# Expert weights issued behind the scatter, the router's copies moved ahead of the first gate, and a second pair of split gate/up areas

### What is the reference?

```python
x = x + 0.5 * ffn(layernorm(x))
x = x + attention(layernorm(x))
x = x + 0.5 * ffn(layernorm(x))

# ffn, for x2 of 1024 x 512
shared_out = (silu(g_s) * u_s) @ shared_w_down.T        # g_s, u_s = split(x2 @ shared_w_gate_up.T)
probs = softmax(x2 @ gate_w.T)
topk_vals, topk_idx = top_k(probs, 2)                   # divided by their sum
out_e = (silu(g) * u) @ w_down[e].T                     # g, u = split(x2 @ w_gate_up[e].T)
return sum of the two chosen out_e, weighted + shared_out
```

### What does the change do?

Before the scatter of the first feed-forward, SyncE issues four experts instead of nine; the other twelve go out between the first tile loads and stores, in quarters of four, each quarter behind the arrival of an earlier one. The clear's arrival is awaited later. In the second feed-forward all sixteen are issued ahead of the scatter, in quarters, and the transfer of expert 13 also waits for the shared slot 3's products. The wait of ScalarE for a tile's weights goes by quarters in both. Shared gate/up pieces 1 and 3 are split into a second pair of areas, which lies over experts 13 and 14. ScalarE copies the first half's logits ahead of the first gate and the second half's behind it; the low half of slot 0 is made behind the choice of experts; GpSimd makes the low half of the first gate/up piece in both feed-forwards. Splits of later gate/up pieces stand ahead of the gate and the multiplication of their slot. Some combines and final additions are interleaved in another order.

```diff
--- before.py
+++ after.py
@@ -1,3 +1,4 @@
+import itertools
 from contextlib import ExitStack
 from collections import namedtuple
 
@@ -29,16 +30,19 @@
 
 TILES = (2 * TOK + NEXP * (P - 1)) // P
 WORDS = TILES // 4 + 1
-EARLY_TILES = 7
-LOADED_HALF = NEXP // 2 * 16
+EARLY_TILES = 9
+QUARTER = NEXP // 4
+LOADED_QUARTER = QUARTER * 16
+LOADED_ALL = NEXP * 16
 ROUNDED = 12582912.0
 DOWN_ORDER = (0, 1, 2, 3, 4, 6, 5, 7)
 DOWN_AT = {s: DOWN_ORDER.index(s) for s in DOWN_ORDER}
-EARLY = (1, 8)
 RING = 4
 GU = HC * 2 * INTER
 FRONT = 2 * INTER
 FW = GU + HID
+WGU_AT = 20 * GU
+HELD_BACK = WGU_AT // FW
 KV, G, D = 8, 4, 128
 ST = SEQ // P
 SCORE_SCALE = float(D) ** -0.5
@@ -111,6 +115,9 @@
 
 
         with ExitStack() as st:
+            with ExitStack() as sub:
+                sb("ahead_of_wgu", [P, WGU_AT], F32, sub)
+                wgu_odd = pair("wgu_odd", [P, HC, 2, INTER], sub)
             experts = sb("experts", [P, NEXP * FW], F32, st)
             xn = sb("xn", [P, TT, HID], F32, st)
             wgu = pair("wgu", [P, HC, 2, INTER], st)
@@ -251,6 +258,10 @@
 
             return ab[0 if s == SLOTS - 1 else s % 2]
 
+        def gate_weights(e):
+
+            return wgu_odd if e % 2 else wgu
+
         def down_weights(e):
 
             return wdn_late if e == NSH - 1 else wdn
@@ -272,7 +283,9 @@
             at = [(word >> 4 * k & NEXP - 1) * FW for k in range(RING + 2)]
             if not loads:
                 return at, None
-            return at, [((word >> 4 * k + 3 & 1) + 1) * LOADED_HALF for k in range(RING + 2)]
+            quarter = LOADED_QUARTER * (QUARTER - 1)
+            early = [(word >> 4 * (k - 1) if k else word << 4) & quarter for k in range(RING + 2)]
+            return at, [e + LOADED_QUARTER for e in early]
 
         def tile_steps(step):
 
@@ -432,41 +445,55 @@
                                  ).then_inc(once.cleared, 16)
 
                 def load_expert(e):
+                    if e == HELD_BACK:
+
+                        sp.wait_ge(ffn[n].u_mm, 4)
                     sp.dma_start(experts[:, e * FW:(e + 1) * FW], ffn_w[e]).then_inc(moe[n].weights, 16)
 
-                for e in range(NEXP // 2):
-
-                    if n == 0 and e == 4:
-                        load_shared(n, 2)
-                    load_expert(e)
+                def quarters_there(count):
+
+                    sp.wait_ge(moe[n].weights, count * LOADED_QUARTER)
+
+                def load_quarter(q):
+                    for e in range(QUARTER * q, QUARTER * q + QUARTER):
+                        load_expert(e)
+
+                load_quarter(0)
                 if n == 1:
-                    load_shared(n, 2)
-
-                sp.wait_ge(moe[n].weights, LOADED_HALF)
-                if n == 0:
-
-                    sp.wait_ge(once.cleared, 16)
-                for e in range(NEXP // 2, NEXP // 2 + EARLY[n]):
-                    load_expert(e)
+                    quarters_there(1)
+                    load_quarter(1)
+                load_shared(n, 2)
+                if n == 1:
+                    for q in (2, 3):
+                        quarters_there(q)
+                        load_quarter(q)
+
 
                 sp.wait_ge(route[n].scattered, 2 * TT * 16)
                 for k in range(4):
                     load_tile(n, 0, k)
-
-
-                left = range(NEXP // 2 + EARLY[n], NEXP)
-                for e in left[:1]:
-                    load_expert(e)
+                later = iter(range(QUARTER, NEXP) if n == 0 else ())
+
+                def load_later(count):
+                    for e in itertools.islice(later, count):
+                        load_expert(e)
+
+                if n == 0:
+                    quarters_there(1)
+                load_later(1)
                 load_tile(n, 1, 0)
-                for e in left[1:3]:
-                    load_expert(e)
+                load_later(2)
                 load_tile(n, 1, 1)
-                for e in left[3:]:
-                    load_expert(e)
+                load_later(1)
                 for k in range(4):
                     store_tile(n, 0, k)
                     if k < 2:
                         load_tile(n, 1, k + 2)
+                    if k % 2 == 0 and n == 0:
+                        if k == 0:
+                            sp.wait_ge(once.cleared, 16)
+                        quarters_there(2 + k // 2)
+                    load_later(2)
                 with sp.Fori(2, TILES // 4) as it:
                     for k in range(4):
                         load_tile(n, it, k)
@@ -535,8 +562,9 @@
             def low_gu(n, e):
 
                 pool.wait_ge(ffn[n].gu_hi, e + 1)
-                nc.gpsimd.tensor_tensor(wgu[1][:].rearrange("p c k i -> p (c k i)"), raw_w[e % 2][:, 0:GU],
-                                        wgu[0][:].bitcast(F32).rearrange("p c k i -> p (c k i)"),
+                w = gate_weights(e)
+                nc.gpsimd.tensor_tensor(w[1][:].rearrange("p c k i -> p (c k i)"), raw_w[e % 2][:, 0:GU],
+                                        w[0][:].bitcast(F32).rearrange("p c k i -> p (c k i)"),
                                         ALU.subtract).then_inc(ffn[n].gu_lo, 1)
 
             def low_dn(n, e):
@@ -570,8 +598,7 @@
                 tile_steps(step)
 
             def feed_forward(n):
-                if n == 1:
-                    low_gu(n, 0)
+                low_gu(n, 0)
 
 
                 pool.wait_ge(route[n].rows, 1)
@@ -684,11 +711,10 @@
                                          bank[norm_bank(n, t)][:].rearrange("p (c t) -> p c t", c=HC),
                                          ACT.Copy).then_inc(norm[n].hi, 1)
 
-            def router(n):
-                for b in range(BATCH):
-                    act.wait_ge(route[n].logits, b + 1)
-                    nc.scalar.activation(logT[b], bank[1 + 2 * b][0:2 * NEXP, :],
-                                         ACT.Copy).then_inc(route[n].out, 1)
+            def router(n, b):
+                act.wait_ge(route[n].logits, b + 1)
+                nc.scalar.activation(logT[b], bank[1 + 2 * b][0:2 * NEXP, :],
+                                     ACT.Copy).then_inc(route[n].out, 1)
 
             def weigh(n):
 
@@ -700,8 +726,11 @@
                 f = ffn[n]
                 act.wait_ge(raw_loaded[e % 2], 16 * (n * NSH // 2 + e // 2 + 1))
 
-                wait(act, f.u_mm, 2 * e)
-                nc.scalar.activation(wgu[0][:].rearrange("p c k i -> p (c k i)"), raw_w[e % 2][:, 0:GU],
+                wait(act, f.u_mm, 2 * (e - 1))
+                if e == NSH - 1:
+
+                    act.wait_ge(moe[n].y_mm, TILES)
+                nc.scalar.activation(gate_weights(e)[0][:].rearrange("p c k i -> p (c k i)"), raw_w[e % 2][:, 0:GU],
                                      ACT.Copy).then_inc(f.gu_hi, 1)
 
             def cut_dn(n, e):
@@ -727,9 +756,9 @@
 
             def shared(n, first, last):
                 for s in range(first, last):
-                    gate(n, s)
                     if s % 2 and s // 2 + 1 < NSH:
                         cut_gu(n, s // 2 + 1)
+                    gate(n, s)
                     if s == SLOTS - 3:
                         cut_dn(n, NSH - 1)
                     high(n, s)
@@ -760,7 +789,7 @@
                     nonlocal at, there
                     j, par = 4 * it + k, k % 2
                     if j <= TILES - 2:
-                        back(1 - par, at[k + 2], there[k + 2] if n == 0 and j < EARLY_TILES else 2 * LOADED_HALF)
+                        back(1 - par, at[k + 2], there[k + 2] if j < EARLY_TILES else LOADED_ALL)
                     if j <= TILES - 2:
                         turned(1 - par, j + 2)
                     if j >= 1:
@@ -779,7 +808,7 @@
 
                 act.wait_ge(route[n].table, 1)
                 at, there = places(act, 0, loads=True)
-                back(0, at[1], there[1] if n == 0 else 2 * LOADED_HALF)
+                back(0, at[1], there[1])
 
                 act.wait_ge(ffn[n].dn_lo, BEFORE // 2)
                 front(at[1])
@@ -936,8 +965,10 @@
                     scaled(2 * n, 1)
                 cut_dn(n, 0)
                 turned_norm(2 * n, 1)
-                shared(n, 0, 1)
-                router(n)
+                router(n, 0)
+                gate(n, 0)
+                router(n, 1)
+                high(n, 0)
                 shared(n, 1, 2)
                 weigh(n)
                 shared(n, 2, BEFORE)
@@ -1058,6 +1089,7 @@
                                                  idxf[:, :, m:m + 1].to_broadcast([P, TT, NEXP]), ALU.is_equal))
                 nc.vector.tensor_tensor(chosen[:], hot[:, 0], hot[:, 1], ALU.add).then_inc(s.chosen, 1)
                 nc.vector.tensor_tensor(below_top[:], top8[:, :, 1], top8[:, :, 0], ALU.subtract).then_inc(s.sub, 1)
+                low(n, 0)
                 return then
 
             def place(n, then):
@@ -1103,8 +1135,9 @@
             def low_gu(n, e):
 
```

(33 more changed lines are left out.)

### What does the profiler show before the change?

One profiled execution on the slowest core, in us unless ns is written; L12 is line 12 of the kernel. 1 busy time (PEld: TensorE's weight loads), 2 busy tenths in 40 slices (PEclk: granted clock), 3 DMA queues, 4 the chain that ended last, 5 costly groups with the idle time before them and its releaser, 6 DMA issues.

```text
span 1133.0 us, 22421 instructions
## 1 busy us (share of the span) xinstructions
PE 1094.1 (97%) x6584; PEld 944.8 (83%) x6584; DVE 798.5 (70%) x2139; ACT 640.1 (56%) x1737; POOL 541.2 (48%) x540
## 2 busy tenths in 40 slices
PE   8979999899999999999999999999999998999997
PEld 6867877689998988998898898898899986778775
DVE  6757868766666667667676676666766777668866
ACT  4347753565656556646555665655665655357750
POOL 1546648165337336426526533733642540456644
PEclk9999999999999999999999999999999999999999
DMA  9995566000200200100110020020010005955556
GB/s 353 409 351 194 190 208 200 40 1 1 94 2 1 93 0 0 51 41 0 37 56 0 0 93 0 0 93 0 0 37 1 1 1 216 375 184 175 185 166 206
DMA packets 38622, 114.85 MB, mean 101 GB/s; under 512 B 4384, under 2 KB 4384, under 8 KB 36512
## 3 DMA queue, kind: packets, MB, share of 16 engines
q1 hardware_dynamic: 33440, 97.30, 23.8%
q0 software_dynamic: 5120, 16.78, 4.3%
HBM read 79.20 MB, written 34.87 MB: 101 GB/s over the span
## 4 chain that ended last, share of the span: by engine, by line
PE 81%; DVE 6%; DMA 4%; ACT 3%; POOL 3%; issue 3%; SPq 0%; POOLq 0%; DVEq 0%; ACTq 0%
PE bank L1610 22%; PE bank L1649 13%; PE bank L1741 9%; PE bank L1682 8%; PE bank L1585 7%; PE bank L1623 6%; PE bank L1596 4%; PE bank L1499 3%; PE bank L1546 2%; POOL yg L593 1%; POOL x_rows L582 1%; PE bank L1518 1%; PE bank L1737 1%; PE bank L1678 1%; DMA xn<-x_rows 1%
## 5 line engine op out<-in xcount | busy, mean ns | idle before, releaser
L611 POOL TENSOR_TENSOR scores<-scores,pinv 128x512 f32<-128x512 f32 (+3 forms) x256 | 180.2, 735 | 205.3 <-DVE pinv L1317 205.3
L1216 DVE TENSOR_TENSOR pT_lo<-bank,pT_hi 128x512 fp32r<-128x512 f32 (+2 forms) x192 | 101.0, 554 | 92.7 <-ACT pT_hi L849 92.5
L554 POOL TENSOR_TENSOR tback_lo<-experts,tback_hi 128x768 fp32r<-128x768 f32 x62 | 114.3, 1845 | 67.1 <-ACT tback_hi L756 67.1
L878 ACT ACTIVATE scores<-scores,nmax 128x512 f32<-128x512 f32 (+3 forms) x256 | 140.5, 561 | 0.0
L1281 DVE CUSTOM_DVE_ANT_0 scores<-bank,causal 128x512 f32<-128x512 f32 (+3 forms) x256 | 112.2, 485 | 1.4 <-issue 0.4
L849 ACT ACTIVATE pT_hi<-bank 128x512 fp32r<-128x512 f32 (+2 forms) x192 | 87.1, 489 | 41.6 <-PE bank L1623 41.5
L1610 PE MATMUL bank<-xnT_hi,wqs_hi 128*128 128x512 f32 x256 | 102.7, 401 | 0.6 <-DVE vv_lo L1220 0.6
L1610 PE MATMUL bank<-xnT_lo,wqs_hi 128*128 128x512 f32 x256 | 101.3, 396 | 0.0
L1610 PE MATMUL bank<-xnT_hi,wqs_lo 128*128 128x512 f32 x256 | 101.2, 395 | 0.0
L1623 PE MATMUL bank<-ident,scores 128*128 128x128 f32 x640 | 90.9, 273 | 2.7 <-DVE pT_lo L1216 2.4
L1623 PEld LDWEIGHTS bank<-ident,scores 128*128 128x128 f32 x640 | 75.5, 141 | 11.8 <-DVE pT_lo L1216 2.6
(11 more groups left out here) (242 smaller groups left out, 3495.5 us busy)
## 6 DMA issues: line engine op xcount, KB each, us to landing
experts<-in_ffn_w SPq DMA_DIRECT2D x32, 768.0 KB, 11.2
xn<-x_rows SPq DMA_DIRECT2D x62, 256.0 KB, 2.8
y_rows<-xn SPq DMA_DIRECT2D x62, 256.0 KB, 2.0
raw_q<-in_wq SPq DMA_DIRECT2D x8, 1024.0 KB, 5.4
raw_d<-in_wd SPq DMA_DIRECT2D x8, 1024.0 KB, 4.7
x_rows<-experts SPq DMA_DIRECT2D x1, 7936.0 KB, 30.1
raw_w<-in_ffn_w SPq DMA_DIRECT2D x8, 768.0 KB, 6.5
raw_kv<-in_wkv SPq DMA_DIRECT2D x8, 512.0 KB, 3.3
```

Of the source, the lines that this page charges most:

```text
L554: nc.gpsimd.tensor_tensor(tback[par][1][:], experts[:, bass.ds(at + FRONT, GU - FRONT)], tback[par][0][:].bitcast(F32), ALU.subtract).then ...
L611: nc.gpsimd.tensor_tensor(s, s, pinv[k % 2][:, i:i + 1].to_broadcast([P, P * (i + 1)]), ALU.mult).then_inc(att.normed, 1)
L878: nc.scalar.activation(s, s, ACT.Exp, bias=nmax[par][:, i:i + 1], scale=-1.0, accum_out=psumr[par][:, i:i + 1]).then_inc(att.exp, 1)
L1216: nc.vector.tensor_tensor(pT[1][:, lo_col:hi_col], bank[b][:, 0:hi_col - lo_col], pT[0][:, lo_col:hi_col].bitcast(F32), ALU.subtract).then ...
```

### How long did it take before?

| what | value |
|---|---|
| time, median of 3 runs | 1135.18 us (1134.87 to 1136.21) |
| profiled execution: time, span | 1134.88 us, 1133.0 us |
| busy, share of the span | PE 97%, PEld 83%, DVE 70%, ACT 56%, POOL 48% |
| busy from 0 to 60 us | PE 55.16 us, DVE 42.82 us, POOL 19.39 us, DMA share 0.99, 382 GB/s |
| busy from 60 to 85 us | PE 19.21 us, DVE 14.82 us, DMA share 0.90, 345 GB/s |
| busy from 1060 to 1133 us | PE 63.74 us, DVE 51.23 us, DMA share 0.57, 184 GB/s |
| clear of x_rows | 7936.0 KB, 30.1 us from issue to landing |
| loads of experts | 32 of 768.0 KB, median 11.2 us from issue to landing |

### Faster or slower?

Run time went up by 1.5%.

The changed kernel takes 1153.1 us (median of 7 runs, 1152.03 to 1156.28) beside 1136.09 us for the kernel before (8 runs). The ratio is 1.0153 with a 95% interval of 1.0137 to 1.0168: slower by some 17 us. Its profiled execution took 1153.82 us with a span of 1152.1 us, against 1134.88 and 1133.0 us before. TensorE's busy time hardly changed (1096.3 us against 1094.1), so the loss is idle time.

The account below looks back on a forecast made before the run. TensorE, 97% busy, was taken to bound the kernel. Gains of 6, 0.7 and 1.1 us sum to 7.8 us, against 1.8 us of new waits, for a forecast of 1129.2 us, range 1125.5 to 1133.5.

Parts of the forecast that it names:

- the strongest one against it: First feed-forward: tiles 6 to 10 queue behind late experts, TensorE stalls some 12 us, about 1139 us; chance of slower 0.08.
- 1.8 us on it in the sum: First feed-forward: new waits from twelve experts (9.4 MB, 25 us of DMA) sharing one queue with tile loads, 1.8 us lost.
- 0.7 us won there: Second feed-forward: the wait at the logits goes, 0.7 us won.
- Earlier scatter: First feed-forward: four experts instead of nine precede the scatter; landing shrinks from 6.6 to about 2.8 us, down at about 58.2.
- 6 us foreseen at the first expert matmuls: First feed-forward: 3.8 at the first gathered tile, 1.7 off the head and about 0.5 of the 1.94 us wait.
- The shorter head: First feed-forward: earlier logit copies and the first split's low half off VectorE take about 1.7 us off, for TensorE and scatter.
- 1.1 at the tail: Kernel end: two of VectorE's final additions, 0.62 us each, fit into its 1.27 us wait for the last gather, 1.1 us won.
- The second pair of areas: Gate/up weights: the second pair takes away no wait that TensorE shows, and counts nothing.

### Why was the prediction wrong?

**Where the loss is.** The change took 1153.1 us where 1129.2 was forecast and 1136.09 had been. The main cause is the place of the late expert weights in SyncE's single order of transfers in the first feed-forward. Between the first tile loads stand twelve experts with waits for whole quarters; the load of tile 8 (the ninth) was issued at 92.47 us, behind an 8.6 us wait for experts 8 to 11 and behind the burst of experts 12 to 15 (3.1 MB), and took 9.28 us to land. TensorE stood still for 13.67 us. With that feed-forward's order of transfers put back (and ScalarE's waits that go with it) and all else kept, the kernel took 1140.38 us instead of 1153.1, 5.5 us above the kernel before instead of 17.0: this order is 11.5 to 12.7 us of the loss.

**The step that failed.** The prediction named this very course as the strongest one against it (tiles 6 to 10 behind late experts and quarter waits, 12 us, about 1139 us), but put 1.8 us on it in the sum, a figure with no working behind it. The stop alone was 13.67 us. What it did not add up is what stands ahead of one tile load: the ring has room for four tiles, 11 us of TensorE's work at 2.84 us each, and from 80.71 us, when SyncE stopped for the quarter, until tile 8 was there at 101.75, 21.0 us went by: 8.6 of waiting, 3.1 of issuing, 9.28 of landing. Moving the last four experts as a burst behind tile 11 gave 1147.88 us and moved the stop there (7.22 us); issuing the same four one by one between tiles gave 1141.69 us. The same bytes follow the scatter, and the kernel takes 11.4 us less than the changed one. The DMA engines moved 303 GB/s from 60 to 118 us in that run and 274 in the changed kernel, so bandwidth over the stretch was not the limit. The Trainium skill, page "DMA: Bandwidth & Descriptors", section "Queues, rings and completion order", says that each DMA engine consumes a queue's descriptors in ring order; the trace agrees, with 9.28 us for a 256 KB load behind four experts against a median of 2.8 us.

**The second feed-forward was left out.** The prediction counted 0.7 us won there and looked for no loss. TensorE waited 7.13 us for the first tile, where it had waited 0.7. The experts used to be issued in two halves, the last one out ahead of the scatter; now each quarter waits for an earlier one, and expert 13 waits for the shared slot's products besides, so the last go out in the middle of the scatter, and from its last piece to the first tile load it took 9.25 us instead of 4.20. With the experts in two halves again and the hold on expert 13 kept, TensorE waited 5.0 us and the kernel took 1149.26 us; that step to the tile load took 7.06 us. With the quarters kept, and the hold and the second pair of areas taken away, it waited 7.0 us and the kernel took 1153.1 us; the step took 9.07 us. With neither, in the run with the engines' new order alone, it waited 1.13 us and the step took 3.20 us. Each is enough by itself to delay the scatter's landing, so their costs don't add. The second feed-forward lost 5.7 us up to its first tile, and with the first one's transfers put back the kernel still took 1140.38 us beside 1134.87: this is worth 4 to 6 us.

**Earlier scatter.** That the scatter would land sooner with five experts fewer ahead of it was right in kind and in size at its last piece: 2.72 us where 2.8 was foreseen and 6.58 had been. The DMA share from 45 to 57 us fell from 1.02 to 0.56. The reading behind it was partly off: the prediction had eight experts and the clear in flight during those 6.58 us, but the clear had landed at 34.5 us and SyncE's wait for the eight ended at 57.59, so what was left were late pieces of the scatter and the ninth expert. And the scatter was down at 60.3 us and not 58.2. Its first piece went out at 36.35, 0.86 us earlier than the 37.21 of before and not 1.7, and its last at 57.57, which is 0.47 us later than the 57.10 of before: from the first piece to the last GpSimd took 21.22 us instead of 19.89, as it did in every run with the engines' new order. Its first, second and fourth piece took 1.87, 1.48 and 1.45 us instead of 1.16, 0.97 and 0.97; no run here shows why. Of 6 us foreseen at the first expert matmuls 4.18 came; the shorter landing is 3.86 of them.

**The shorter head.** The prediction took the low half of the first gate/up weights off VectorE and counted the time as won. GpSimd did it in 2.63 us, and in that time one of VectorE's normalising instructions took 2576 ns instead of 544, so the 1.22 us saved on VectorE were paid for with about 2 us of delay ahead of TensorE's first gate/up matmuls (14.29 us, was 12.57). The waits for normalised rows (0.99 us) and for the copied logits (0.66 us), which the prediction counted, are gone, but TensorE now waits 2.7 us in place of 0.3 for the normalised rows of the first half. The Trainium skill, page "SBUF — State Buffer", section "Who interferes with whom", describes a port pair which VectorE and GpSimd share and which one of them holds for a whole instruction; the trace agrees with that, since GpSimd's instruction ends at 12.03 us and VectorE's next one after the slow one starts at 12.2, but no run here took GpSimd's instruction away alone. The engines' new order with all transfers as before took 1134.87 us beside 1135.23, a ratio of 0.9994 (0.998 to 1.0008): the 3.5 us foreseen for it (1.7 at the head, 0.7 at the second router, 1.1 at the tail) are not there, although the 0.7 us wait at the second router is gone and the tail gave its 1.2 us.

**The second pair of areas.** The prediction counted nothing for it, because TensorE showed no wait for these weights. With the pair and the hold on expert 13 taken away together, the kernel took the same 1153.1 us, with executions from 1150.59 to 1159.2, so that held within the noise. The pair's own cost is the hold, which alone keeps TensorE waiting 5.0 us in the second feed-forward, and that was not counted.

**The clock after the stop.** The prediction has no term for this. From 89 to 96 us TensorE's granted clock was 0.68 and from 96 to 102 us 0.50, the lower of its two levels (1.2 GHz); before the stop it was 1.00. The windows (length, busy time of each engine, clock, DMA share, GB/s):

```profile
89.00:96.00 7.00, 0.00 (x0) 0.00 (x0) 0.00 (x0) 0.00 (x0) 1.63 (x1) 0.68 0.80 275
96.00:102.00 6.00, 0.21 (x1) 0.21 (x2) 0.00 (x0) 0.00 (x0) 0.00 (x0) 0.50 1.02 383
```

The stop began at 88.1 us. The first tile after it took 4.6 us (101.79 to 106.40) instead of 2.84, so the stop cost some 1.8 us more than its length.

### What carries over to other kernels?

When transfers of two kinds share one order of issue, price a move by the position of the urgent ones: add up the waits and the bytes that stand ahead of each small load that the bound engine needs, and compare with what is loaded ahead, here four tiles of 2.84 us. Put bulk loads one at a time between the urgent ones, and put no wait for bulk data ahead of an urgent issue. When a change alters the same code for two stages, work out both: here the stage that wasn't looked at lost some 6 us.

### What was not expected of the hardware?

A 128x512 VectorE instruction with one input that takes 544 ns took 2576 ns beside a GpSimd subtraction of 2.63 us, so work moved to GpSimd was not free for VectorE. GpSimd's sixteen pieces of the first scatter took 21.22 us instead of 19.89 with the engines' new order, and the cause is open. Two delays of the same transfers, of which either alone leaves a wait of 5.0 or 7.0 us, made 7.13 us together, so neither could be read off by taking the other away.
